# One core, five chained layers: batch-wise entry into the last routed layer, and four smaller reorderings

**Trace summary.** The page is one execution under the profiler, slowest core; times in us unless marked ns, Lnnn a source line. Parts: engine busy times, 40 slices in busy tenths (PEclk is TensorE's granted clock), DMA queues, the critical chain, the costliest instruction groups (busy, mean ns, idle before and its releaser), DMA issues.

```text
span 669.6 us, 9331 instructions
## 1 busy us (share of the span) xinstructions
PE 626.8 (94%) x3136; PEld 471.4 (70%) x3136; DVE 463.0 (69%) x873; ACT 327.3 (49%) x752; POOL 389.1 (58%) x271
## 2 busy tenths in 40 slices
PE   7898998999989999999999998999879979999997
PEld 5565555768657686776866487777446659999997
DVE  4577886988879898888898846755686735433333
ACT  2555852927629084471823424464134634655552
POOL 3656798878788767677774503243100314777872
PEclk9998998999999999999999999999699998999999
DMA  9700000000100005001410051610440101455400
GB/s 315 281 1 1 0 1 0 1 0 1 33 0 1 1 22 231 0 1 69 165 34 1 1 222 77 253 62 1 161 169 1 45 0 37 160 189 179 146 24 17
DMA packets 12522, 48.64 MB, mean 73 GB/s; under 512 B 1856, under 2 KB 2240, under 8 KB 11200
## 3 DMA queue, kind: packets, MB, share of 16 engines
q1 hardware_dynamic: 11776, 46.79, 18.9%
q10 hardware_dynamic: 704, 1.32, 0.6%
HBM read 47.84 MB, written 0.26 MB: 72 GB/s over the span
## 4 chain that ended last, share of the span: by engine, by line
PE 68%; DVE 14%; POOL 7%; ACT 5%; issue 4%; DMA 1%; SPq 0%; DVEq 0%; POOLq 0%; ACTq 0%
PE ps L1650 10%; PE ps L1923 6%; PE ps L1925 6%; PE ps L1924 6%; POOL psums L493 5%; PE ps L1638 3%; PE ps L1639 3%; PE ps L1637 3%; PE ps L1916 3%; PE ps L1691 2%; PE ps L1620 2%; PE ps L1597 2%; PE ps L1596 2%; PE ps L1598 2%; PE ps L1562 2%
## 5 line engine op out<-in xcount | busy, mean ns | idle before, releaser
L493 POOL TENSOR_TENSOR psums<-psums,S 128x512 f32<-128x512 f32 x108 | 141.1, 1306 | 14.0
L1650 PE MATMUL ps<-S,V 128*128 128x512 f32 x256 | 129.0, 592 | 0.3 <-ACT S L683 0.3
L1032 DVE SCALAR_TENSOR_TENSOR S<-ps,krstd,maskT 128x512 f32<-128x512 f32 x128 | 95.5, 747 | 37.6 <-PE ps L1639 32.0
L1637 PE MATMUL ps<-QH,KH 128*128 128x512 f32 x128 | 92.1, 720 | 1.1 <-DVE S L1032 1.0
L1058 DVE TENSOR_TENSOR S<-S,ps 128x512 f32<-128x512 f32 x128 | 79.1, 676 | 8.9 <-PE ps L1663 8.9
L683 ACT ACTIVATE S<-S 128x512 f32<-128x512 f32 x128 | 73.1, 635 | 7.0 <-DVE S L1058 7.0
L1022 DVE TENSOR_TENSOR ps<-ps,S 128x512 f32<-128x512 f32 x104 | 71.5, 687 | 0.0
L572 POOL TENSOR_TENSOR guL<-gu,guH 128x1408 fp32r<-128x1408 f32 x16 | 51.5, 3219 | 34.1 <-ACT guH L850 34.1
L1479 DVE SCALAR_TENSOR_TENSOR h<-ps,comb,sg 128x176 f32<-128x176 f32 x64 | 22.7, 396 | 64.8 <-ACT sg L896 64.8
L477 POOL TENSOR_TENSOR KL<-K,KH 128x512 fp32r<-128x512 f32 x32 | 45.0, 1406 | 30.8 <-ACT K L620 23.3
L1650 PEld LDWEIGHTS ps<-S,V 128*128 128x128 f32 x256 | 46.4, 189 | 14.6 <-issue 5.0
(11 more groups left out here) (275 smaller groups left out, 1624.0 us busy)
## 6 DMA issues: line engine op xcount, KB each, us to landing
gu<-in_gu SPq DMA_DIRECT2D x16, 704.0 KB, 5.4
dn<-in_down SPq DMA_DIRECT2D x12, 384.0 KB, 3.1
ctxF<-in_ctxT SPq DMA_DIRECT2D x8, 512.0 KB, 12.2
wo<-in_wo SPq DMA_DIRECT2D x2, 2048.0 KB, 12.9
w<-in_w SPq DMA_DIRECT2D x1, 2560.0 KB, 8.7
d<-in_d SPq DMA_DIRECT2D x1, 2304.0 KB, 14.9
wsw<-in_wsw SPq DMA_DIRECT2D x1, 2048.0 KB, 7.3
w<-in_w SPq DMA_DIRECT2D x1, 2048.0 KB, 8.0
```

Of the source, the lines that this page charges most:

```text
L493: nc.gpsimd.tensor_tensor(psums[n % 2][:], S[:, 0, :] if j == 1 else psums[n % 2][:], S[:, j, :], ALU.add).then_inc(psum_step, 1)
L1032: nc.vector.scalar_tensor_tensor(out=S[:, j, :].rearrange("p (h q) -> p h q", h=GH), in0=SC[j % 3][:].rearrange("p (h q) -> p h q", h=GH), ...
L1637: mm(SC[j % 3][:], KH[:, keys], QH[:], start=True, stop=False)
L1650: last = mm(PO[:], V[n // 2 % 2][:, j, n % 2, :], S[:, j, :], start=(j == 0), stop=(j == NT - 1))
```

**Old kernel.**

- time, median of three: 671.15 us
- the profiled execution: 671.47 us
- its span in the trace: 669.6 us
- TensorE busy (matmul): 626.8 us, 94%
- VectorE busy: 463.0 us, 69%
- ScalarE busy: 327.3 us, 49%
- GpSimd busy: 389.1 us, 58%
- chain that ended last: TensorE, VectorE, GpSimd, ScalarE: 68%, 14%, 7%, 5%

**Task.**

```python
x = x + L0_xattn(ln(x), ctx)      # 16 query heads over 2048 context tokens, 4 key/value heads, masked softmax
x = x + L0_attn(ln(x))            # cumulative weighted values, then a SwiGLU of width 1024
x = x + L0_ffn(ln(x))             # 8 experts, top 1, and a shared expert
x = x + L1_xattn(ln(x), ctx)      # linear recurrence over ctx: only its mean is needed
x = x + L1_attn(ln(x))            # rope, windowed attention, 16 heads
x = x + L1_ffn(ln(x))             # below

# L1_ffn: 32 experts of width 176, six per token, and a shared expert of width 352
scores = sigmoid(xf @ w_router); sfc = scores + corr_bias
# the 4 best of 8 groups by the sum of their top two, then the 6 best experts in them
combine[t, e] = scores[t, e] for the six chosen, else 0
eo = silu(xf @ gate_w[e]) * (xf @ up_w[e]) @ down_w[e]
out = sum_e combine[:, e] * eo + silu(xf @ sh_gate_w) * (xf @ sh_up_w) @ sh_down_w
```

**Patch.** Five things are changed together.

- Start: the first four value fills get PSUM banks of their own; query projections alternate between two banks; the first query weights are loaded on the Sync queue behind two context chunks; x is transposed ahead of the first keys; the sums over the context move in VectorE's order; some context splits move.
- Cross-attention: the low part of the key/value weights is made by VectorE instead of GpSimd.
- Routed layer 0: five places for split weights instead of four; the units of batch 0 end five units before the end; batch 0's way out and the first projection of the next attention go into the last two units.
- Attention 1: the projections, transposes and batch 1's tail are reordered; the output weights are loaded later.
- Way into the last routed layer: each batch is completed, normalised, transposed and routed by itself, batch 0 under batch 1's last attention steps; the shared expert's split weights have a place of their own, so the first two experts' weights are split ahead too; sigmoid comes from tanh instead of exp, and the filler matmuls go.

```diff
-UNITS0 = [(0, 0), (1, 0), (0, 1), (1, 1), (2, 0), (2, 1), (3, 0), (3, 1), (4, 0), (4, 1),
-          (5, 0), (6, 0), (7, 0), (8, 0), (5, 1), (6, 1), (7, 1), (8, 1)]
+UNITS0 = [(0, 0), (1, 0), (0, 1), (1, 1), (2, 0), (2, 1), (3, 0), (3, 1), (4, 0), (5, 0), (6, 0), (7, 0), (8, 0),
+          (4, 1), (5, 1), (6, 1), (7, 1), (8, 1)]
+NS0 = 5
+FIRST6 = {(0, 0): 1, (1, 0): 2, (0, 1): 3, (1, 1): 4}
...
+        guSH, guSL = (at(n, [P, KD, 2 * SHW], AT_CTX + i * 6 * KB, F32R) for i, n in enumerate(("guSH", "guSL")))
...
+        FILLS = [MB, SC[2], PR[0], PR[1]] + [PR[0]] * (NV - 4)
+        def query_bank(u):
+            return PR[1] if u and u % 2 == 0 else PO
...
-            load_context(0)
+            load_context(0, range(0, 2))
+            load_queries(0)
+            load_context(0, range(2, NC))
...
-            act.dma_start(wq[:, :, 0:GW], a["wq"][:, :, 0:GW]).then_inc(in_wq[0], 16)
-            act.dma_start(bq[:, 0:GW], a["bq"][:, 0:GW].broadcast_to([P, GW])).then_inc(in_bq[0], 16)
...
-            half(-1, lambda: weights_low(0), lambda: context_low(0, 0))
-            half(0, splits=lambda: (context_low(0, 1), context_low(0, 2)))
-            half(1, lambda: weights_low(1), lambda: context_low(0, 3))
+            half(-1, lambda: (context_low(0, 0), context_low(0, 1)))
+            half(0, splits=lambda: (context_low(0, 2), context_low(0, 3)))
+            half(1)
...
+            def weights_low(n):
+                def between(j):
+                    if n in (0, 2) and j == 11:
+                        dve.wait_ge(wkv_high, n // 2 + 1)
+                        nc.vector.tensor_tensor(wkvL[:, :, 0:KD * 2 * P], wkvF[:, :, 0:KD * 2 * P], wkvH[:].bitcast(F32),
+                                                ALU.subtract).then_inc(wkv_low, 1)
...
-            gate_up_low(0, 0, gush, 2 * SHW)
-            gate_up_low(1, 1, gu1[0], 2 * CW)
-            pool.wait_ge(var_ready, 14)
-            rsqrt(rstd[:, 0:B], var[:, 0:B], B).then_inc(rstd_ready, 1)
+            gate_up_low(0, 1, gu1[0], 2 * CW)
+            gate_up_low(1, 0, gu1[1], 2 * CW)
+            norm(14, 26, 1)
+            pool.wait_ge(guH_ready, 3)
+            nc.gpsimd.tensor_tensor(guSL[:], gush[:], guSH[:].bitcast(F32), ALU.subtract).then_inc(guL_ready, 1)
             down_low(0, 0, dnsh[:], SHW // P)
...
             for u in range(1, NU0):
                 turn0(u)
                 if u + 2 < NU0:
                     gate_up0(u + 2)
+                if u == NU0 - 1:
+                    pe.wait_ge(xT_ready, 8)
+                    pe.wait_ge(in_kv5, 16)
+                    project5(0)
                 down0(u)
+                if u == NU0 - 2:
+                    turn_batch(xn, 8, 0)
...
-            add_to_x(7)
-            normalise_x(14, 10)
-            split_tokens(xH, xL, 3)
-            dve.wait_ge(exp1_done, 1)
...
+            route_groups(0)
+            products6(0, None, range(1))
+            route_experts(0)
+            turned6(0, SHW // P, range(1))
+            routed_stats(1)
+            routed_tokens(1)
+            copy_batch(11, 1)
+            split_routed(1)
             dve.wait_ge(comb_ready, 1)
-            step6(0, SHW // P, (0, 0))
+            products6(1, (0, 0), range(1))
+            route_groups(1)
+            products6(0, None, range(1, B))
+            turned6(0, SHW // P, range(1, B))
+            route_experts(1)
+            dve.wait_ge(comb_ready, 2)
+            products6(1, (0, 0), range(1, B))
...
-            turn(xn, 10, PAUSES[5])
-            for b in range(B):
-                last = over_tokens(ps[4][:, b * E1:(b + 1) * E1], b, router1)
-            last.then_inc(r1_done, 1)
...
+            for s in range(B * NKV + 4):
+                if s == B * NKV + 2:
+                    gate_up6(0, 0, None, SHW)
+                if s == B * NKV + 1:
+                    pe.wait_ge(xT_ready, 10)
+                    logits1(0)
+                if s == B * NKV + 3:
+                    pe.wait_ge(h6_ready, FIRST6[0, 0])
+                    turn6(0, shared)
...
+            gate_up6(1, 0, 1, CW)
             pe.wait_ge(xL_ready, 3)
-            for b in range(B):
-                gate_up6(0, b, 0, SHW, first=True)
-            pe.wait_ge(exp1_done, 1)
-            step6(0, 0, range(NB - SHW // P, NB), first=True)
+            turn_batch(xn, 11, 1)
+            down6(0, 0, 0, SHW // P, first=True)
+            pe.wait_ge(xT_ready, 11)
+            logits1(1)
+            gate_up6(0, 1, None, SHW)
+            pe.wait_ge(h6_ready, FIRST6[0, 1])
+            turn6(1, shared)
+            gate_up6(1, 1, 1, CW)
+            down6(0, 1, 0, SHW // P, first=True)
```

More of the change, by code:

```diff
@@ L371, in _, with load_context @@
             sp.dma_start(consts[:, 0, :], a["consts"][:, 0:P]).then_inc(in_ident, 16)
-            def load_context(b):
-                for c in range(NC):
+            def load_context(b, chunks=range(NC)):
+                for c in chunks:
                     sp.dma_start(ctxF[:, b, :, c * GW:(c + 1) * GW],
@@ L502, in context_low, with half @@
                                         ALU.subtract).then_inc(ctx_low, 1)
[L504 to L509, removed]
+            def half(n, splits=lambda: None):
                 keys = n + 2 < NG
@@ L518, in half @@
                     key_norms(n + 2, 1)
-                sum_probs(n + 1, range(NT // 2, 11))
-                weights()
-                sum_probs(n + 1, range(11, NT))
+                sum_probs(n + 1, range(NT // 2, NT))
                 splits()
@@ L742, in _ @@
                     query_squares(m + 2)
-                if 2 <= m < 2 + NC:
-                    context_high(1, m - 2)
+                if m < NC:
+                    context_high(1, m)
             act.wait_ge(in_bv, 16)
-            half(-1, lambda: weights_high(0), lambda: context_high(0, 0))
-            half(0, splits=lambda: (context_high(0, 1), context_high(0, 2)))
-            half(1, lambda: weights_high(1), lambda: context_high(0, 3))
+            half(-1, lambda: weights_high(0), lambda: (context_high(0, 0), context_high(0, 1)))
+            half(0, splits=lambda: (context_high(0, 2), context_high(0, 3)))
+            half(1, lambda: weights_high(1))
             for n in range(2, NG - 1):
@@ L859, in values5, with silu6, turned6, scores_tanh @@
                                      ACT.Copy).then_inc(v5_ready, 1)
+            def silu6(step, width, batches=range(B)):
+                for b in batches:
+                    fixed = isinstance(step, int) and step < 2
+                    act.wait_ge(gu6_done, FIRST6[step, b] if fixed else B * step + b + 1)
+                    nc.scalar.activation(sg6[:, b, 0:width], ps[2 * b][:, 0:width], ACT.Silu).then_inc(silu6_done, 1)
+            def turned6(step, n, batches=range(B)):
+                for b in batches:
+                    act.wait_ge(t6_done, B * step + b + 1)
+                    nc.scalar.activation(hTH[:, b, 0:n, :].rearrange("p k t -> p (k t)"), ps[4 + b][:, 0:n * P],
+                                         ACT.Copy).then_inc(hTH_ready, 1)
+            def scores_tanh(b):
+                act.wait_ge(r1_done, b + 1)
+                nc.scalar.activation(sc1[:, 0, b], ps[4 + b][:, SHW:SHW + E1], ACT.Tanh, scale=0.5).then_inc(tanh1_done, 1)
+            def down_high(step, par, src, n):
+                nc.scalar.activation(dnH[par][:, 0:n], src, ACT.Copy).then_inc(dnH_ready, 1)
+            def split_down(step, c, turn, first=False):
+                lo, hi = BLOCKS[c]
+                act.wait_ge(in_dn[c], 16 * (turn + 1))
+                if not first:
+                    act.wait_ge(d6_done, step - 1)
+                down_high(step, (c + 1) % 2, dn1[:, lo:hi], hi - lo)
             for s in range(B * NKV + 3):
@@ L881, in _ @@
                     last.then_inc(exp5, 1)
+                if s == B * NKV + 1:
+                    silu_tables()
+                    scores_tanh(0)
+                    down_high(0, 0, dnsh[:], SHW // P)
+                if s == B * NKV + 2:
+                    silu6(0, SHW, range(1))
+                if s == B * NKV:
+                    act.wait_ge(in_sh, 32)
+                    nc.scalar.activation(guSH[:], gush[:], ACT.Copy).then_inc(guH_ready, 1)
                 if 0 <= s - 3:
@@ L886, in _ @@
                 if s == B * NKV - 3:
-                    act.wait_ge(in_sh, 32)
-                    gate_up_high(0, 0, gush, 2 * SHW)
+                    split_gate_up(1, 0, 0)
                 if s == B * NKV - 2:
[L890 to L898, removed]
-                for b in range(B):
[L900 to L912, removed]
+                    split_gate_up(2, 1, 0)
+                if s == B * NKV + 2:
+                    split_down(1, 0, 0, first=True)
             def step6(step, n, more=True, gu_next=None, dn_next=None):
@@ L928, in after @@
                 return (c + n) % NCH, turn + (c + n) // NCH
[L930 to L938, removed]
+            turned6(0, SHW // P, range(1))
```

(220 more changed lines are left out.)

129 lines of the change are left out of this document (60 added, 69 removed).

**After the run.** The edit saved 2.5% of the run time.

The changed kernel takes 655.31 us (median of four runs, 653.69 to 656.41) against 671.35 us before: a ratio of 0.9748 with a 95% interval of 0.9712 to 0.9785. Its profiled execution took 656.41 us, the longest of the four, with a span of 654.6 us.

What follows compares the result with a forecast made beforehand. TensorE was taken to bound the kernel, busy 94% of the span. Its terms, waits removed with the half clock behind them, summed to 18 us, less 1 for waits that reappear: 17, so 654 us, range 646 to 662.

Steps and rivals of the forecast that it cites:

- the start's new PSUM banks: Start: own banks, a second query bank and moved context sums take most waits of value fills and query projections: 5 us.
- weight split moved off GpSimd: Attention: the split goes to VectorE, so GpSimd's sums no longer queue behind it: 4 us counted of 4.7.
- way out of the routed layer 0: Between routed layer 0 and the next attention: batch 0 ends five units early, its projection fills the gap: 3 us.
- new way into the last routed layer: Before the last routed layer: batch 0's products run under batch 1's normalisation: 6 us, after about 1 us for serial routing.
- slower side: Five experts in a row outrun GpSimd's splits and late query weights hold the start: 675 us, chance of slower 0.03.

**Why the total held and four of its terms did not.**

The forecast was 654 us by a sum of 17 us, in a range of 646 to 662; 655.31 us was measured, 16.0 us below 671.35. That the total held is luck: its four terms missed in both directions, one by about 5 us too little, three by 1 to 3 us too much, and what the parts measured, 9.9, 2.7, about 0 and 3.3 us, happens to add up to 15.9.

**The main cause is the start's new PSUM banks.** Put alone into the kernel before, the start's part brought 671.43 down to 660.01 us, 9.9 us by its ratio of 0.9852. Without the banks, with the new order of loads and of VectorE's and ScalarE's work kept, the kernel took 669.80 us. The prediction named the two waits rightly, 3.8 us of value fills for ScalarE's evictions and 3.2 us of query projections for the bias add, but put the gain, with the lower clock behind them, at 5 us. That term was mis-sized: in the trace of the changed kernel the first value product of the cross-attention comes 9.2 us earlier. TensorE's idle time ahead of it fell from 11.0 to 4.1 us, as both waits went whole, and with them two that were left out of the sum, 1.1 us of the key transposes for ScalarE and 1.0 us for the load of the context; 2.0 us came back where query transposes now wait for GpSimd. The other 2.3 us are TensorE's busy time: before, the projection after the longest wait took 3.65 us instead of 1.88, at a granted clock of 0.76 between 53 and 60 us.

**The weight split moved off GpSimd** was put at 4 us. Between the first value product and the routed layer 0 the shift grew from 9.2 to 11.9 us, 2.7 us. The subtraction takes 1.22 us on VectorE instead of 2.37 on GpSimd, and TensorE's waits for GpSimd's sums fell from 4.9 to 2.4 us: the sums are still a little late. No run had this part by itself, but the kernel with the start's part alone bounds it: there the same waits are still 4.9 us, and the routed layer 0 begins at 414.34 us, against 411.62 with all five parts. So the traces give this part, with the context splits that move along with it, 2.7 us.

**The step that failed outright is the way out of the routed layer 0**, where finishing batch 0 five units early and projecting it into the gap was to bring 3 us. At the first projection the shift had indeed grown by 4.5 us. But with that part undone the kernel took 654.40 us: no gain can be measured here. Two things were missed. The first is that the half clock counted into the 3 us is no fixed price of the old way. From the first product of the routed layer 0 to the third scores of the attention, the old way out took 77.3 us in the kernel before and 78.0 us in the changed kernel with that part undone, where the first projection ran for 3.78 us; with the start's part alone it took 73.9 us, as that projection, behind the same waits, took 1.98. The new way took 75.9 us, so it gains about 2 us on the old one where that meets the half clock, and loses about 2 us where it doesn't. The second is batch 1. Its residual, linear branch and three normalisations run one behind the other through VectorE and GpSimd, and VectorE's new order puts the residual behind two rotations, 3.8 us after the last unit's products instead of 0.8. TensorE reached batch 1's transpose before its tokens were there, waited 2.77 us, and ran the next projection in 3.08 us instead of 1.88. With batch 1's chain earlier in VectorE's order, and all else as changed, the stretch took 72.3 us and the kernel 651.12. The prediction followed batch 0 only; the later of the two batches sets when the attention can go on.

**The new way into the last routed layer** was put at 6 us and is worth 3.3: with the old way in the kernel took 658.63 us. The step was to fill 7.7 us of fillers and waits with batch 0's products, and it does. What it missed is a collision: GpSimd's split of the shared weights, 3.43 us long, now runs while VectorE prepares batch 0. A 128x4 multiplication on VectorE that takes 0.17 us elsewhere took 2.29 us under it, the router's product waited 2.45 us, and the output product behind it took 3.76 us instead of 1.89. With that split cut to 16 columns, which leaves out the low part of those weights, the kernel took 651.36 us, 4.0 us less. The old way in had such a collision too: in the kernel before, a 128x256 normalisation took 1.88 us instead of 0.41 under a subtraction of 1.80 us, and TensorE waited 2.1 us for it. The Trainium skill, in "SBUF — State Buffer", section "Who interferes with whom", says that VectorE and GpSimd share one pair of SBUF ports, held for a whole instruction, and that single-input multiplications from SBUF may need it while reductions do not. The trace agrees: under the same split a reduction took its usual 0.69 us.

**The slower side** needed GpSimd's splits to be outrun by five experts in a row, and late query weights. Neither came: in the list of waits of the changed kernel no product of the routed layer 0 waits for GpSimd's split, where one waited 0.5 us before, and the first query projection starts at 11.18 us right behind the first value fill.

**What to carry to other kernels.**

When TensorE waits for an eviction, look first for a bank that is free at that moment: here such banks gave 6.5 of the 9.5 us by which the first value product came earlier with the start's part alone, and the order of the work the other 3.0. When the work of one batch is pulled forward, follow the other batch to its next hand-over, for the gain stays only if both arrive. Before moving a long GpSimd instruction, look at which short VectorE instructions it will lie over; and count the half clock behind a wait as a chance and not as a fixed price, for behind the same waits one projection took 3.78 us in three traces and 1.98 in another. Differences of 2 or 3 us between two kernels then need several runs of each.

**What the runs showed of the hardware.**

- Under a GpSimd subtraction of two SBUF tensors, a VectorE multiplication of 128x4 took 2.29 us instead of 0.17, a 128x8 minimum of two SBUF tensors took 1.78 us instead of 0.16 under another subtraction of 1.80 us, and a 128x512 reduction took its usual 0.69 us.
- Single TensorE waits of 2.77 and 2.45 us, in stretches that had other short waits, were followed by matmuls at half speed (1.2 instead of 2.4 GHz), with a mean granted clock of 0.61 (479 to 487 us) and 0.69 (523 to 534 us); where the same waits were 1.23 and 0.33 us, the granted clock of the same stretches was 1.00. This is the first of them with the wait at 1.23 us, in the kernel whose VectorE takes batch 1's residual earlier (us, busy time of TensorE, weight loads, VectorE, ScalarE, GpSimd, each with its instructions, then the clock, DMA share and GB/s):

```profile
479.00:487.00 8.00, 6.04 (x24) 3.39 (x24) 6.02 (x14) 3.30 (x11) 0.00 (x0) 1.00 0.53 214
```

- The waits alone don't decide the clock. Behind four waits of 0.6, 1.4, 0.9 and 0.5 us the same projection took 3.78 us in the kernel before and 1.98 us with the start's part alone, where the granted clock was 1.00 from 460 to 490 us; in the kernel before it was 0.77 from 475 to 490 us.
- The runs of one kernel differ with it: with the old way out of the routed layer 0 in the changed kernel, 651.82 us went with a mean granted clock of 0.997, and 657.15 us with 0.987.
